# Two score chunks between the halves of each gate-and-up chain

**Profile.** The page is one execution under the profiler, slowest core; times in us unless marked ns, Lnnn a source line. Parts: engine busy times, 40 slices in busy tenths (PEclk is TensorE's granted clock), DMA queues, the critical chain, the costliest instruction groups (busy, mean ns, idle before and its releaser), DMA issues.

```text
span 2484.9 us, 49213 instructions; the slowest of 8 cores (2482.7 to 2484.9 us)
## 1 busy us (share of the span) xinstructions
PE 2424.4 (98%) x17696; PEld 1114.1 (45%) x17696; DVE 1534.3 (62%) x1607; ACT 1446.4 (58%) x1508; POOL 133.0 (5%) x255
## 2 busy tenths in 40 slices
PE   5799999999999999999999999999999999999999
PEld 2345544444444444444444444444444444444444
DVE  2566556688888888888888888888888000000000
ACT  3667623588888888888888888888888000000000
POOL 1000000000000000000000000000000000000000
PEclk9899999999999999999999999999999999999999
DMA  9354324223323332332233223323322955555552
GB/s 215 128 148 150 77 52 68 45 42 52 57 51 58 65 63 46 61 52 46 46 65 65 46 46 52 59 46 65 56 46 42 232 128 109 93 112 111 110 110 49
DMA packets 56522, 196.32 MB, mean 79 GB/s; under 512 B 7008, under 2 KB 7136, under 8 KB 52192
## 3 DMA queue, kind: packets, MB, share of 16 engines
q0 software_dynamic: 35120, 126.04, 30.1%
q1 hardware_dynamic: 21168, 67.14, 7.9%
HBM read 298.21 MB, written 16.78 MB: 127 GB/s over the span
## 4 chain that ended last, share of the span: by engine, by line
PE 96%; ACT 1%; issue 1%; DVE 1%; DMA 0%; DVEq 0%; SPq 0%; ACTq 0%
PE ps L419 36%; PE ps L475 22%; PE ps L364 10%; PE ps L379 9%; PE ps L292 8%; PE ps L330 5%; PE ps L386 2%; PE ps L284 1%; PE ps L398 1%; ACT xn L693 1%; PE ps L301 1%; PE ps L306 1%; ACT ptab L763 0%; DVE st_sb L494 0%; DMA xs<-x_n 0%
## 5 line engine op out<-in xcount | busy, mean ns | idle before, releaser
L763 ACT ACTIVATE ptab<-ps,negb_sb 128x1024 bf16<-128x1024 f32 x1024 | 1124.5, 1113 | 223.6 <-PE ps L364 194.5
L419 PE MATMUL ps<-xn,ring 64*128 64x512 bf16 x8192 | 1017.8, 377 | 0.2 <-DVE g_sb L601 0.2
L619 DVE TENSOR_TENSOR acc<-acc,ptab 128x1024 f32<-128x1024 f32 x704 | 861.8, 1224 | 71.2 <-ACT ptab L763 7.5
L419 PEld LDWEIGHTS ps<-xn,ring 64*128 64x128 bf16 x8192 | 422.6, 94 | 463.5 <-issue 54.9
L364 PE MATMUL ps<-qa,kv 64*128 64x512 bf16 x2048 | 394.0, 379 | 5.1 <-ACT ptab L763 2.9
L664 DVE SCALAR_TENSOR_TENSOR out_sb<-ps,bo_sb,xr_sb 128x512 f32<-128x512 f32 x32 | 22.5, 745 | 520.6 <-PE ps L475 520.6
L379 PE MATMUL ps<-ptab,kv 128*64 128x512 bf16 x2048 | 266.8, 382 | 0.3 <-ACT ptab L763 0.3
L475 PE MATMUL ps<-kv,ring 128*128 128x512 bf16 x1024 | 226.4, 379 | 0.0
L364 PEld LDWEIGHTS ps<-qa,kv 64*128 64x128 bf16 x2048 | 109.5, 94 | 197.8 <-issue 113.5
L475 PEld LDWEIGHTS ps<-kv,ring 128*128 128x128 bf16 x1024 | 100.1, 98 | 121.0 <-issue 0.4
L379 PEld LDWEIGHTS ps<-ptab,kv 128*64 128x64 bf16 x2048 | 105.2, 109 | 108.1 <-issue 29.5
(11 more groups left out here) (74 smaller groups left out, 1403.9 us busy)
## 6 DMA issues: line engine op xcount, KB each, us to landing
xs<-x_n SPq DMA_DIRECT2D x32, 1024.0 KB, 6.6
ring<-wg_t POOLq DMA_DIRECT2D x64, 512.0 KB, 7.2
ring<-wu_t POOLq DMA_DIRECT2D x64, 512.0 KB, 9.8
ring<-wd_t POOLq DMA_DIRECT2D x64, 512.0 KB, 6.0
ring<-wq_t POOLq DMA_DIRECT2D x16, 512.0 KB, 6.3
spill<-gst SPq DMA_DIRECT2D x32, 256.0 KB, 9.0
ring<-wo_t POOLq DMA_DIRECT2D x16, 512.0 KB, 8.3
xr_sb<-xr_t SPq DMA_DIRECT2D x16, 512.0 KB, 8.6
```

The costliest lines, as they stand in the source:

```text
L419: mm = t.matmul(bank(6 + up), wslot(wi + up)[r:r + 64, 128 * dc:128 * (dc + 1)], xn[r:r + 64, 8192 * th + TW * dc:8192 * th + TW * (dc + 1 ...
L619: v.tensor_tensor(acc[:, :], before, ptab[:, o:o + 1024], ALU.add).then_inc(ve_ad, 1)
L763: s.activation(ptab[:, o:o + 1024], ps[:, 1024 * u:1024 * (u + 1)], AF.Exp, bias=negb_sb[:, :], scale=0.125).then_inc(ac_exp, 1)
```

**Old kernel.**

| what | before |
|---|---|
| times of three runs | 2485.77, 2651.05, 2960.39 us |
| profiled execution | 2486.45 us |
| its span, slowest core | 2484.9 us |
| TensorE busy | 2424.4 us (98%) |
| VectorE busy | 1534.3 us (62%) |
| ScalarE busy | 1446.4 us (58%) |
| granted TensorE clock, all cores | 0.994 to 0.995 |
| chain that ended last | PE 96%; line 419 (gate and up) 36%, line 364 (scores) 10% |
| exponentials, line 763 | 1024 of 1113 ns |

**Computes.**

```python
xn = _layernorm(x)
# attention
Q, K = _rope(xn @ Wq.T + bq, xn @ Wk.T + bk);  V = xn @ Wv.T + bv
w = softmax(einsum('bhqd,bhkd->bhqk', Q, K) / sqrt(64))
attn = einsum('bhqk,bhkd->bhqd', w, V) @ Wo.T + bo
# feed-forward
gated = silu(einsum('bsd,hd->bsh', xn, w_gate)) * einsum('bsd,hd->bsh', xn, w_up)
return x + attn + einsum('bsh,dh->bsd', gated, w_down)
```

**Change tried.** The steps of a chain pair are dealt out anew behind the eight chunks. `SPLITS[e - 1]` to `SPLITS[e]` are the steps behind chunk e, for e from 2 to 7: before 5, 5, 6, 5, 5, 6, after 8, 8, 0, 6, 5, 5. Step 16 comes behind chunk 5 in both; after the change chunks 4 and 5 both lie between step 15 and step 16, where before only chunk 5 did. An empty share is skipped. Nothing else is changed, and the number of matmuls is the same.

```diff
-SPLITS = (0, 0, 5, 10, 16, 21, 26, 32)
+SPLITS = (0, 0, 8, 16, 16, 22, 27, 32)
...
-                if e >= 2:
+                if e >= 2 and SPLITS[e] > SPLITS[e - 1]:
                     ffn_in(b // VGRP, SPLITS[e - 1], SPLITS[e])
```

**Effect.** Run time went up by 1.2%.

The six runs of the changed kernel have a median of 2534.13 us (2514.86 to 2644.01); the six runs of the kernel before have 2486.15 us (2485.39 to 2960.39). In three of the six runs of the changed kernel one die ran at a lower granted clock (0.935 to 0.988); the median counts such runs, and the ratio leaves them out. The ratio is 1.0118, with a 95% interval of 1.0101 to 1.0136: the change makes the kernel slower by 1.2%, or about 29 us. The profiled execution took 2515.76 us.

What follows compares the result with a forecast made beforehand. The prediction took TensorE to bound the kernel (busy 98% of the span). A net loss of 0.09 to 0.22 us per period, times 128, gave 12 to 28 us: likeliest 2503 us beside the profiled 2486, range 2472 to 2524.

Steps and rivals of the forecast that it cites:

- The wait that the change removes: Attention stage: second half, behind one score chunk, waits for the first half's end; 0.11 us per chain, some 14 us, gone.
- The holds that it adds: Scores of chunks 6 and next period's 1 wait for exponentials: 5.70 held to 5.85 us; chunk 1 at 9.01, before 8.79.
- The reason given for the larger hold: Chunk 1's score: five steps behind chunk 7, not six, leave the exponential less cover; up to 0.22 us net per period.
- The prediction's own rule: Attention scores: each waits for the exponential two chunks before, so cannot follow its second predecessor in under 1.87 us.
- a credit for a wait that is hardly there: Chain start: earlier tanh input removes a 0.13 us wait (0.34 less 0.21), cutting the loss to 0.09 us per period.
- The way to no slowdown: Attention stage: ScalarE's queue absorbs unevenness, new holds vanish, both old waits go; 128 x 0.24 is 31 us, or 2456 us.

**Why the prediction had the direction right and the size too small.**

The prediction was 2503 us, 17 above the profiled execution before; the change made the kernel 29 us slower (ratio 1.0118, 1.0101 to 1.0136).

**The main cause.** In the changed order TensorE does all 16 steps of a chain's first half between chunks 2 and 4 of the scores, so chunks 2, 3 and 4 come 1.95 us apart, and ScalarE, which needs about 1.1 us for each, sits idle 0.83 us before the exponentials of chunks 3 and 4. The work missed there is due later. Chunk 4 comes 3.90 us behind chunk 2, where it came after 2.60 before; the exponentials of chunks 4 to 7 then fill 4.27 us; chunk 6 has to wait for the first of them, whose PSUM half it needs, and chunk 1 of the next period for the last. The period went from 11.38 to 11.61 us, and 0.231 x 128 is 29.6 us, all of the loss. That the wait for the exponentials is the cause, and not TensorE's own order, was shown by halving the columns of the exponentials and partial sums in both kernels: the changed order then was the faster one, 2463.51 against 2477.70 us. The halving shortens VectorE's additions (the partial sums) too, but these are not the cause: the exponentials of chunks 2, 3, 4 and 7 start 0.59 to 0.60 us behind their scores, and what exponentials waited for additions came to 26.6 us before the change and 27.9 after.

**The wait that the change removes: right.** The prediction gave the wait for the first half's end 0.11 us a period. After the change the second half starts two plain pitches behind the two scores, and with the short exponentials the two orders differ by 0.11 us a period, 14 us in all.

**The holds that it adds: right in size.** The prediction held chunk 6 for 0.15 us and found chunk 1 late by up to 0.22 us net of the removed wait. In the trace chunk 6 was held 0.13 us and chunk 1 0.34 us (1255.69 for 1255.13 + 0.215). Before, chunk 1 was held 0.14 us as well, and the first half's wait took 0.11. So 0.47 - 0.25 is 0.22 us net; the periods say 0.231.

**The reason given for the larger hold: wrong.** The prediction blamed the share behind chunk 7, five steps and not six. With six steps there and the rest of the change kept (8, 8, 0, 5, 5, 6), the kernel took 2516.19 us, the same, and chunk 1 was loaded 4.97 us behind chunk 4 in both. The prediction's own rule says the same: with six steps there it again holds chunk 1 to 9.01 us behind chunk 2, so its sum did not rest on this reason. The path leads from chunk 4 over its exponential to chunk 6, then over the five steps behind chunk 6 to chunk 7, and over its exponential to chunk 1; both deals have five steps behind chunk 6. The exponential of chunk 7 starts 1.14 us behind the one before it, where queued ones follow after 1.00. So with fewer steps behind chunk 6 chunk 1 might come up to 0.14 us sooner, 18 us in 128 periods: an estimate from these rows, which no run tried. What decided the orders that were run is how late chunk 4 comes. With the first half dealt evenly as before and the two adjacent chunks one place later (5, 5, 6, 0, 8, 8), chunk 4 kept its time, and the kernel took 2470.63 us, 0.6% under the one before.

**The step that failed: a credit for a wait that is hardly there.** The prediction gave back 0.13 us a period for a wait at the chain's start (0.34 us from chunk 2 to the first step, where 0.21 is plain) that an earlier tanh would end, and so put the loss between 0.09 and 0.22 us a period, 12 to 28 us in all, and its likeliest time 17 us up. That distance was read from one period. Over the 124 periods of the trace before that start after 500 us it averages 0.228 us, and only 2 of them show more than 0.25 (both 0.33); the one that was read is one of the two. So there was 0.01 us to give back, not 0.13. Without that credit the sum is 0.22 x 128, 28 us, and the forecast 2514 us; 2515.76 us was measured.

**The way to no slowdown** was that ScalarE's queue would absorb the unevenness. It could not: what ScalarE lost in its idle stretches of 0.83 us it could only win back in spare time later in the period, and from chunk 4 to chunk 7 it had next to none.

**What to carry to other kernels.**

When work of one engine is dealt out between requests to another, look first at when each request is issued, and follow the chain from the late request to the next point where the first engine needs an answer: request, answer, the request that waited for it, and the work between. A step moved from one share off that chain to another changed nothing here. Grouping filler ahead of requests starved the consumer and crowded its work at the end, and cost 1.2% here; the same grouping behind the last requests was 0.6% faster than the nearly even shares before. And before a small wait is multiplied by the number of periods, check it over all periods and not in the one that happens to be on the page.

**What the runs showed of the hardware.**

Behind a score (64 rows by 128 columns of the array) the first values matmul (128 by 64) starts 0.32 us later in the changed kernel (1255.69 to 1256.01), and not 0.215; the first score behind the values and partial denominators comes 0.31 us later too (1246.48 to 1246.79). The Trainium skill, "TensorEngine Tiling (Array Packing)", section "Key Properties", says that a change of the tiling mode drains TensorE; these rows agree, with about 0.1 us for each of the two changes in a period. No run changes the mode alone, so that the mode is what costs it is not shown. All six traces have both distances (0.31 to 0.32 us in the median).

An exponential of 128 x 512 took 0.687 us, and one of 128 x 1024 took 1.113: the half is not half. Queued exponentials of 128 x 1024 start 1.00 to 1.01 us apart, so each overlaps the next by about 0.11 us. The Trainium skill, "ScalarE: Activation LUTs", section "What ACT_TABLE_LOAD costs", gives about 0.093 us for that overlap; these rows agree to within 0.02 us.
